# A three-layer decoder step on one core: first batch's state sums, weight preparation and second batch's scan slots rearranged ahead of the loop

**Trace summary.** One profiled execution on the slowest core, in us unless ns is written; L12 is line 12 of the kernel. 1 busy time (PEld: TensorE's weight loads), 2 busy tenths in 40 slices (PEclk: granted clock), 3 DMA queues, 4 the chain that ended last, 5 costly groups with the idle time before them and its releaser, 6 DMA issues.

```text
span 1401.8 us, 28031 instructions
## 1 busy us (share of the span) xinstructions
PE 1302.3 (93%) x8288; PEld 1116.3 (80%) x8288; DVE 1213.2 (87%) x2925; ACT 1017.9 (73%) x2282; POOL 626.2 (45%) x517
## 2 busy tenths in 40 slices
PE   4455999999999999999999999999999999999996
PEld 2223888889898888889898888989888888888885
DVE  3989799999999999999999999999999999895333
ACT  4455778788778788787878788787877887775542
POOL 2454544544454544554555535444545534540100
PEclk9665999999999999999999999999999999999997
DMA  5122111220212111211212111221112111110000
GB/s 187 38 91 67 55 45 62 69 66 31 73 61 71 61 37 65 67 65 38 64 60 71 61 41 61 67 65 50 62 50 71 61 39 61 65 35 1 5 1 8
DMA packets 32843, 78.83 MB, mean 56 GB/s; under 512 B 3824, under 2 KB 15408, under 8 KB 32784
## 3 DMA queue, kind: packets, MB, share of 16 engines
q1 hardware_dynamic: 32336, 77.90, 16.8%
q10 hardware_dynamic: 448, 0.20, 0.1%
HBM read 75.46 MB, written 2.62 MB: 56 GB/s over the span
## 4 chain that ended last, share of the span: by engine, by line
PE 74%; DVE 16%; issue 6%; ACT 2%; DMA 1%; DVEq 0%; POOL 0%; SPq 0%; ACTq 0%; POOLq 0%
PE gb L452 27%; PE st L437 7%; PE st L438 7%; PE st L439 7%; DVE state L974 5%; PE gaps L466 5%; PE fb L507 4%; PE sums L476 4%; DVE state L982 3%; DVE ysum L988 2%; DVE vz L1025 2%; PE mb L636 1%; PE fb L492 1%; PE gaps L518 1%; PE sums L526 1%
## 5 line engine op out<-in xcount | busy, mean ns | idle before, releaser
L452 PE MATMUL gb<-vals,p_t 128*128 128x128 f32 x4096 | 525.3, 276 | 2.8 <-DVE acc L1086 2.4
L452 PEld LDWEIGHTS gb<-vals,p_t 128*128 128x128 f32 x4096 | 503.0, 192 | 28.6 <-issue 12.3
L863 POOL TENSOR_TENSOR db<-dtu,b_all 128x512 f32<-128x512 f32 x256 | 357.9, 1411 | 74.0 <-DVE state L974 63.5
L974 DVE TENSOR_TENSOR_SCAN state<-da,db 128x512 f32<-128x512 f32 x256 | 335.1, 1309 | 13.0 <-POOL db L863 4.1
L679 ACT ACTIVATE p_t<-st 128x512 f32<-128x512 f32 x512 | 301.9, 591 | 35.0 <-PE st L439 34.2
L888 POOL TENSOR_TENSOR q_lo<-q_all,q_hi 96x256 fp32r<-96x256 f32 x128 | 109.0, 852 | 360.6 <-ACT q_all L766 360.6
L437 PE MATMUL st<-q_hi,key_hi 97*128 97x512 f32 x512 | 230.8, 451 | 9.3 <-ACT p_t L679 9.3
L688 ACT ACTIVATE da<-dt,a_neg 128x256 f32<-128x256 f32 (+1 forms) x512 | 229.5, 500 | 1.4 <-POOL dt L901 1.2
L718 ACT ACTIVATE w<-gaps 128x512 f32<-128x512 f32 x256 | 152.8, 597 | 78.4 <-PE gaps L466 78.4
L438 PE MATMUL st<-q_lo,key_hi 97*128 97x512 f32 x512 | 203.3, 397 | 0.0
L439 PE MATMUL st<-q_hi,key_lo 97*128 97x512 f32 x512 | 202.3, 395 | 0.0
(11 more groups left out here) (147 smaller groups left out, 1897.4 us busy)
## 6 DMA issues: line engine op xcount, KB each, us to landing
b_all<-bc_rows SPq DMA_DIRECT2D x64, 512.0 KB, 3.6
c_all<-bc_rows SPq DMA_DIRECT2D x64, 512.0 KB, 4.9
x_t<-in_x_t SPq DMA_DIRECT2D x16, 128.0 KB, 2.0
x_tok<-in_x SPq DMA_DIRECT2D x16, 128.0 KB, 4.6
out<-out_tok SPq DMA_DIRECT2D x16, 128.0 KB, 1.8
w<-in_w SPq DMA_DIRECT2D x2, 512.0 KB, 9.4
p_t<-in_wq_t SPq DMA_DIRECT2D x1, 512.0 KB, 6.1
p_t<-in_wo SPq DMA_DIRECT2D x1, 512.0 KB, 7.5
```

What stands on the lines that cost most here:

```text
L452: m = mm(gb[:, k:k + H], p_t[:, kt, a, 128 * qt:128 * qt + 128], vals[:, kt, 2 * (h // 2) + a, :], start=kt == 0 and k == 0, stop=kt == KT ...
L863: tt(db[:, n % RING], dtu[:, :, :], b_all[:, n % HALF:n % HALF + 1, :].to_broadcast([128, CT, L]), ALU.mult).then_inc(db_ready, 1)
L974: v.tensor_tensor_scan(state[:, :], da[:, n % RING].rearrange("p c t -> p (c t)"), db[:, n % RING].rearrange("p c t -> p (c t)"), 0.0, ALU ...
```

**Old kernel.**

- median of 3 runs: 1404.1 us
- profiled execution, its time: 1403.55 us
- its span: 1401.8 us
- TensorE busy: 1302.3 us (93%)
- VectorE busy: 1213.2 us (87%)
- ScalarE busy: 1017.9 us (73%)
- GpSimd busy: 626.2 us (45%)
- mean granted TensorE clock: 0.962
- TensorE busy in 200 to 280 us: 79.24 of 80 us
- VectorE busy in 200 to 280 us: 74.99 of 80 us
- first scan of batch 0 starts: 31.97 us
- `vals`, `wqk_lo`, `key_lo`, `key_sum`, `key_gap` on VectorE: 45.40 to 50.85 us

**Computes.**

```python
# state-space layer
dA  = exp(dt[..., None] * A);  dBu = (dt * u)[..., None] * Bm[:, :, None, :]
h_t = dA_t * h_{t-1} + dBu_t                    # 16 states n
y   = einsum('lbin,bln->bli', h_seq, Cm) + u * D
y   = (y * silu(gate)) @ out_proj_w.T;  x = layernorm(x + y)
# attention: q = x Wq, k = ctx Wk, v = ctx Wv; softmax over 1024 keys; out Wout + bout
# experts: top 2 of 8 by sigmoid router, square(relu(x W1)) W2
```

**Change tried.** Eight things move; nothing in iterations 1 and later changes its order.

1. Batch 0's state sum goes from VectorE to TensorE: `add_state` is left out, scans alternate between two PSUM tiles, each product is written to a ring of eight tiles (`hc_first`), read one scan later, and TensorE adds it into PSUM with the identity as weights.
2. Batch 1's states are spread anew over the slots of iterations -1 and 0: 1 in slot 7 (three before), then 1, 1, 3, 3, 3, 3 (before: 1, 3, 2, 3, 1, 2).
3. `key_sum`, `key_gap`, `key_lo` and the shifted weights `vals` are made in slots 2 and 4 of iteration -2, `wqk_lo` after `y` of batch 0.
4. TensorE's fold moves to slot 4 of iteration -2, and its waits behind the fold to where the data is used.
5. ScalarE's roundings of the keys and of w1 move to slots 3 and 2 of iteration -2, GpSimd's `w1_lo` to slot 3.
6. Batch 0's last three step operations (`step_w`, `dt`, `dtu`) go from GpSimd to VectorE, and GpSimd's `ysum` start for batch 0 to slot 1 of iteration -1.
7. `ident`, `ctx_t` and `w1` are loaded first and have their own semaphore.
8. Four memsets of constants on VectorE become eighteen smaller ones, so that VectorE's loop begins 14 instructions later in its program than it would.

```diff
+SECOND_SCANS = {(-1, 6): (None, None, 0), (-1, 7): (1, None, None), (0, 0): (2, None, None), (0, 1): (3, None, None), (0, 2): (4, 5, 6), (0, 3): (7, 8, 9), (0, 4): (10, 11, 12), (0, 5): (13, 14, 15)}
+def first_added(h):
+    return [n - 1 for n in SCANS[(h - 1) % HEADS] if n] + [N - 1] * (h == FIRST)
...
+        def hc_first(n):
+            return p_t[:, n % KT, :, :]
...
+            def first_sum(n):
+                pe.wait_ge(hc_ready, n + 1)
+                mm(gb[:, :], ident[:, :], hc_first(n).rearrange("p c t -> p (c t)"), start=n == 0, stop=False).then_inc(ysum_done, 1)
+            def first_skip():
+                pe.wait_ge(skip_ready, 1)
+                mm(gb[:, :], ident[:, :], ysum[:, :, :].rearrange("p c t -> p (c t)"), start=False, stop=True).then_inc(first_summed, 1)
...
+                    if at(i, -2) and h == 4:
+                        fold()
+                    if at(i, -2) and h == 7 or at(i, -1) and h <= FIRST:
+                        for n in first_added(h):
+                            first_sum(n)
+                        if h == FIRST:
+                            first_skip()
                     if at(i, -1) and h < FIRST:
                         for k in value_parts(h):
                             first_values(k)
...
-            ms(key_hi[CD:CD + 1, :].bitcast(F32), -1.0).then_inc(consts_set, 1)
-            ms(key_lo[CD:CD + 1, :].bitcast(F32), 0.0).then_inc(consts_set, 1)
-            ms(q_lo[CD:CD + 1, :, :].bitcast(F32), 0.0).then_inc(consts_set, 1)
-            ms(mx[:, :, :].bitcast(F32), 0.0).then_inc(consts_set, 1)
+            for lo in range(0, KEYS, 256):
+                ms(key_hi[CD:CD + 1, lo:lo + 256].bitcast(F32), -1.0).then_inc(consts_set, 1)
+                ms(key_lo[CD:CD + 1, lo:lo + 256].bitcast(F32), 0.0).then_inc(consts_set, 1)
+            for h in range(HEADS):
+                ms(q_lo[CD:CD + 1, h, :].bitcast(F32), 0.0).then_inc(consts_set, 1)
+            for qt in range(QT):
+                ms(mx[:, qt, :].bitcast(F32), 0.0).then_inc(consts_set, 1)
...
+            def first_steps():
+                dve.wait_ge(step_w_ready, 1)
+                v.tensor_tensor(step_w[:, :, :], step_e[:, :, :], step_w[:, :, :], ALU.subtract).then_inc(step_r_ready, 1)
...
+                v.tensor_tensor(dt[:, :, :], step_s[:, :, :], step_w[:, :, :], ALU.add).then_inc(dt_ready, 1)
...
+                v.tensor_tensor(dtu[:, :, :], dt[:, :, :], u[:, :, :], ALU.mult).then_inc(dtu_ready, 1)
...
             def scan(js, n):
...
-                if due(past := N * js + n):
+                if at(js, 0):
+                    if n >= 2:
+                        dve.wait_ge(hc_ready, n - 1)
+                elif due(past := N * js + n):
                     dve.wait_ge(ysum_done, past)
-                v.tensor_tensor_scan(state[:, :], da[:, n % RING].rearrange("p c t -> p (c t)"),
+                v.tensor_tensor_scan((fb if at(js, 0) and n % 2 else state)[:, :], da[:, n % RING].rearrange("p c t -> p (c t)"),
...
                     def read_part(k):
-                        if valid(jd) and SCANS[h][k] is not None:
-                            read_out(jd, SCANS[h][k])
+                        if at(jd, 0) and ns[k] is not None:
+                            if ns[k]:
+                                read_out(0, ns[k] - 1)
+                            if ns[k] == N - 1:
+                                read_out(0, N - 1)
+                        elif valid(jd) and ns[k] is not None:
+                            read_out(jd, ns[k])
...
+                    if at(i, -2) and h == 2:
+                        key_pairs()
+                    if at(i, -2) and h == 4:
+                        low_keys()
+                        shifted_weights()
...
+                        if at(js, 0):
+                            dve.wait_ge(first_summed, 1)
+                            v.tensor_tensor(y[:, :, :], gb[:, :].rearrange("p (c t) -> p c t", c=CT), gate[:, :, :], ALU.mult).then_inc(y_ready, 1)
+                            low_queries()
```

More of the change, by code:

```diff
@@ L35 @@
 DECAYS = [(5, None, None), (6, 7, 8), (9, 10, None), (11, 12, 13), (14, None, None), (15, None, None), (None, 0, 1), (2, 3, 4)]
+SECOND_SCANS = {(-1, 6): (None, None, 0), (-1, 7): (1, None, None), (0, 0): (2, None, None), (0, 1): (3, None, None), (0, 2): (4, 5, 6), (0, 3): (7, 8, 9), (0, 4): (10, 11, 12), (0, 5): (13, 14, 15)}
+SECOND_DECAYS = {(-1, 6): (None, 0, 1), (-1, 7): (2, None, None), (0, 0): (3, None, None), (0, 1): (4, None, None), (0, 2): (5, 6, 7), (0, 3): (8, 9, 10), (0, 4): (11, 12, 13), (0, 5): (14, 15, None)}
 FIRST = 6
@@ L59, in value_parts, with scans_at, decays_at @@
     return range(2 * KT * h // FIRST, 2 * KT * (h + 1) // FIRST)
+def scans_at(i, h):
+    return SECOND_SCANS.get((i, h), SCANS[h]) if isinstance(i, int) else SCANS[h]
+def decays_at(i, h):
+    return SECOND_DECAYS.get((i, h), DECAYS[h]) if isinstance(i, int) else DECAYS[h]
+def first_added(h):
+    return [n - 1 for n in SCANS[(h - 1) % HEADS] if n] + [N - 1] * (h == FIRST)
 def due(count):
@@ L238, in decoder @@
         front_loaded = sem("front_loaded")
+        keys_loaded = sem("keys_loaded")
         others_loaded = sem("others_loaded")
@@ L293, in decoder @@
         ysum_done = sem("ysum_done")
+        first_summed = sem("first_summed")
         y_ready = sem("y_ready")
@@ L331, in decoder @@
         ]
+        key_loads = [(ident[:, :], d["ident"]), (ctx_t[:, :], d["ctx_t"]), (w1[:, :], d["w1"])]
         other_loads = [
-            (ident[:, :], d["ident"]), (ctx_t[:, :], d["ctx_t"]), (wq_t[:, :, :], d["wq_t"]), (wk_t[:, :, :], d["wk_t"]),
+            (wq_t[:, :, :], d["wq_t"]), (wk_t[:, :, :], d["wk_t"]),
             (wv_t[:, :, :], d["wv_t"]), (wo[:, :, :], d["wo"]), (out_w[:, :, :], d["out_w"]),
@@ L336, in decoder @@
             (router_w[:, :], d["router_w"]), (earlier[:, :, :, :], d["earlier"].partition_broadcast(128)),
-            (w1[:, :], d["w1"]), (w2[:, :, :], d["w2"]),
+            (w2[:, :, :], d["w2"]),
         ]
-        FRONT, OTHERS = 16 * len(front_loads), 16 * len(other_loads)
-        CONSTS = 6
+        FRONT, KEYS_IN, OTHERS = 16 * len(front_loads), 16 * len(key_loads), 16 * len(other_loads)
+        CONSTS = 2 * (KEYS // 256) + HEADS + QT + 2
         x_tok_dram = d["x"].rearrange("b (q p) d -> b p q d", p=128)
@@ L351, in other_weights @@
             def other_weights():
+                for dst, src in key_loads:
+                    sp.dma_start(dst, src).then_inc(keys_loaded, 16)
                 for dst, src in other_loads:
@@ L399, in fold @@
             def fold():
+                pe.wait_ge(keys_loaded, KEYS_IN)
                 pe.wait_ge(others_loaded, OTHERS)
@@ L411, in fold, with folded @@
                         m.then_inc(fold_full, 1)
-                pe.wait_ge(fold_set, 4)
+            def folded():
                 pe.wait_ge(consts_set, CONSTS)
@@ L415, in fold @@
                 pe.wait_ge(ident_r_set, 1)
+            def first_sum(n):
[4 more added lines that the diff above has]
+                mm(gb[:, :], ident[:, :], ysum[:, :, :].rearrange("p c t -> p (c t)"), start=False, stop=True).then_inc(first_summed, 1)
             def first_values(k):
                 kt, half = k // 2, k % 2
+                if k == 0:
+                    pe.wait_ge(fold_set, 4)
                 if k >= 2:
@@ L542, in iteration @@
                         m.then_inc(mb_full, 1)
+                    if at(i, -2) and h == 4:
+                        fold()
+                    if at(i, 0) and h == 0:
+                        folded()
+                    if at(i, -2) and h == 7 or at(i, -1) and h <= FIRST:
[3 more added lines that the diff above has]
+                            first_skip()
                     if at(i, -1) and h < FIRST:
@@ L639, in iteration @@
                         weigh(g, hd, 1, pairs)
-            run_pipeline(pe, iteration, fold)
+            run_pipeline(pe, iteration)
         @block.scalar
@@ L652, in _, with high_keys, high_experts, fold @@
             act.wait_ge(a_neg_set, 1)
-            def fold():
-                act.wait_ge(others_loaded, OTHERS)
+            def high_keys():
                 fn(key_hi[0:CD, :], ctx_t[:, :], ACT.Copy).then_inc(key_hi_set, 1)
                 fn(ident_r[:, :], ident[:, :], ACT.Copy).then_inc(ident_r_set, 1)
+            def high_experts():
+                act.wait_ge(keys_loaded, KEYS_IN)
+                fn(w1_hi[:, :], w1[:, :], ACT.Copy).then_inc(w1_hi_set, 1)
+            def fold():
                 for f in range(2):
@@ L667, in fold @@
                        ACT.Copy).then_inc(fold_set, 1)
-                fn(w1_hi[:, :], w1[:, :], ACT.Copy).then_inc(w1_hi_set, 1)
             def keep_values(k):
@@ L731, in decay_part @@
                     def decay_part(k):
-                        n = DECAYS[h][k]
+                        n = decays_at(i, h)[k]
                         if valid(jd) and n is not None:
@@ L751, in iteration @@
```

(74 more changed lines are left out.)

**Forecast.** TensorE, busy all the time from 140 us, was taken to bound the kernel, so only the start could gain: 16 us (first batch) plus 7 us (second batch) less 1 us for memsets gives 22 us, 1382 us, range 1370 to 1396.

**After the run.** The edit saved 0.74% of the run time.

The changed kernel took 1394.93 us (median of 4 runs, 1393.3 to 1395.15) against 1404.88 us for the kernel before (4 runs): ratio 0.9926, 95% interval 0.9909 to 0.9944. It is 10 us faster; 22 us were forecast.

The account below looks back on a forecast made before the run.

Parts of the forecast that it names:

- 16 x 1.0 = 16 us: Start, batch 0: without the addition and with alternating tiles, each of 16 states takes VectorE about 1.9 us, not 2.9.
- The exchange: Start, batch 0: moving the state sum from VectorE to TensorE was to bring y 11 us forward.
- moved preparation and step operations: Start, before y: vals and key work moved into VectorE's idle time save 4 us, the step operations about 1 us.
- I take 5 us back: Start, TensorE: 17 extra passes of 512 columns overfill the time left, even with some clock rise; 5 us are deducted.
- Net 7 us: Start, batch 1's states: four fewer ahead of the first scores save 11.6 us of VectorE; about 2 us return as wait.
- 30.3 + 11.6 = 41.9 of 40 us: Slots 2 to 5: VectorE's earlier busy time plus four returning states overfills the slots, costing about 2 us of wait.
- Less 1 us for the 14 extra memsets: Constants on VectorE: the 14 extra memsets cost 1 us of the summed gain.
- The strongest way to end slower: VectorE's loop: shifted start or new phase against TensorE costs ten iterations 2.5 us each, about 1407 us; slower, chance 0.05.

**Why the prediction was right in direction and wrong in size.**

The forecast was 1382 us (1370 to 1396) and a gain of 22 us. The time, 1394.9 us, is inside the range, and the direction, the place (the start alone) and the unchanged pace of the loop (78.5 us per iteration both before and after, but for a few longer ones; the forecast called it 80) were right. The gain measured is 10 us, less than half.

The main cause of the measured 10 us is that batch 0's state-space part ends earlier: y, the product of its summed states with the gate, starts at 87.7 us in place of 98.7, because its additions left VectorE and because weight preparation and step operations moved out of its way. With the additions put back on VectorE alone y came at 91.3 us, 7.4 us ahead of the kernel before, and the kernel took 1395.1 us, a ratio of 0.9941 to the kernel before beside 0.9926. By these profiles the larger part is the moved preparation and steps, which were not parted from each other, and the move to TensorE gives 3.5 us at y. Kernels with the same work up to y differ by 4.8 us from first scan to y, so these 3.5 us stand for 1.4 to 6.2.

Two terms of the sum failed. The forecast had y 16 us earlier, and it came 10.9 us earlier: 5 us short. It had 7 us more from batch 1's new slots, and the lead grew by 0.8 us up to batch 1's first pair of heads: 6 us short. Another 3 us went back later (11.7 to 8.5 us of lead). Point by point:

- **A state costs VectorE 1.0 us less, "16 x 1.0 = 16 us", less 5 us for TensorE's passes: this step failed.** The exchange was to bring y 11 us forward and brought 3.5. The moved preparation and step operations, put at 5 us, brought 7.4. With 15 of the additions and 14 of the value tiles cut to 32 of 512 columns, so that TensorE's passes weigh little, y came at 82.9 us, 8.4 us ahead of the kernel with the additions on VectorE, and not 16. Where the rest went can be read from VectorE's time between the first scan and y. Against the kernel with the additions put back its busy time falls by 10.2 us, and its idle time grows by 7.3 us: freed of its own work, it waits for others. The largest waits are 4.0 us for a step operation on ScalarE and 2.4 us for the last additions on TensorE, a hand-over that the sum did not hold. Where nothing holds VectorE, a state takes 2.11 us and not 1.9 (3.4 us over 16 states, an estimate from four of them; the scans there last 1.23 to 1.49 us).
- **"I take 5 us back" for TensorE's 17 extra passes: near in size, by another path, and partly luck.** The forecast counted passes against the time left. But until the end VectorE waits for no addition: three additions hold the value tiles for 4.0 us, ScalarE waits 3.5 us for those tiles, and VectorE waits 4.0 us for a step operation queued behind them on ScalarE. With the value tiles alone cut to 32 columns that wait is 0.5 us. What it costs goes with the clock: the thin passes bring y 4.9 us forward, but in a kernel with all passes whole, whose clock stayed at 2.4 GHz from 50 to 87 us, the three additions took 2.9 us, the wait was 2.2 us, and y came within 1.6 us of the thin one.
- **"Net 7 us" for batch 1's new slots: this step failed too, and by the most.** With the old slots put back the changed kernel took 1390.0 us against 1394.9 (ratios to the kernel before 0.9902 and 0.9926, intervals overlapping), and from y to batch 1's first pair it is 133.6 us with the old slots, 133.5 with the new. The 5.8 us gained ahead of the first scores are given back, 5.6 us, before batch 1's. The forecast added VectorE's work to an average (30.3 + 11.6 = 41.9 of 40 us) and called 1.9 us the whole price. In those 40 us VectorE is then busy 37.8 and TensorE only 35.6; that the added work comes late within its slots is our reading, and was not tested by itself.
- **"Less 1 us for the 14 extra memsets": the mechanism was missed.** The 14 instructions keep VectorE's loop at the place in its program where it was before (instruction 857 in both). With four memsets it starts at 843, fetches 46 more packets of instructions, waits about 7 us at every jump back, and the kernel takes 1458.8 us. So the memsets are worth 64 us, and without them the whole change would have been slower by 4%. The 1 us did not show: with four memsets the first scan came at 30.88 us, with eighteen at 30.78. The strongest way to end slower that the forecast named, a stall of the looped iterations by the shifted start, was thus real, but of 7 us and not 2.5 per iteration, and the memsets are what averts it. The forecast took the loop's start as shifted by 14 instructions against the kernel before; counted out, additions left away and operations added ahead of the loop make up for the 14, and it is not shifted at all.
- **What went back later, and was in no term.** From batch 1's first pair on, five intervals from a pair of heads to the same pair of the next batch are 0.9 to 1.1 us longer than usual, one in the kernel before. In one of them GpSimd's product starts at 443.05 us and VectorE's scan 0.03 us later, and the scan lasts 2.35 us; an iteration on, the scan starts first and lasts 1.23 us. Timelines of both engines after the change, GpSimd first:

```profile
443.05 1.29 POOL L922 TENSOR_TENSOR db<-dtu,b_all 128x512 f32<-128x512 f32 x1 [0.18 <-DMA c_all<-bc_rows]
...
522.97 3.25 POOL L922 TENSOR_TENSOR db<-dtu,b_all 128x512 f32<-128x512 f32 x2 [0.48 <-DMA c_all<-bc_rows]
```

```profile
443.08 2.35 DVE L1053 TENSOR_TENSOR_SCAN state<-da,db 128x512 f32<-128x512 f32 x1
...
522.69 1.23 DVE L1053 TENSOR_TENSOR_SCAN state<-da,db 128x512 f32<-128x512 f32 x1
```

A DMA releases that product, so its start does not follow VectorE's: it was 0.03 us ahead of the scan once and 0.28 us behind it the next time. Two of the five long intervals lie in the looped part, where the variants whose loop did not stall had none to three; whether the changed kernel meets them more often by its design was not tested. The other four were not traced to a scan.

**What to carry to other kernels.**

Work taken off the engine that sets the pace gives back only as much as the next engine in line leaves: here 10.2 us less of busy time brought y 3.5 us forward. Follow each instruction put ahead of others on an in-order engine to who waits behind it, two engines on. Work moved into slots that are full on average was paid for again here, 5.6 of 5.8 us. After any edit ahead of a hardware loop, look at where the loop starts in each engine's program and at the number of instruction packets: a shift of 14 instructions was worth 64 us, six times the measured gain. And before a difference at a mark is given a cause, look at how far kernels with the same work up to that mark lie apart.

**What the runs showed of the hardware.**

- **Loop start.** A VectorE loop of 330 instructions that starts at instruction 857 or 874 of its program jumps back with no visible wait; starting at 843 it waits about 7 us at each jump, and instruction packets come at the jump. Where the limit lies between 843 and 857 was not looked for.
- **Less work, lower clock.** With 15 of 17 additions cut to a sixteenth of their columns the granted clock between 30 and 88 us was 0.68 (in phases at 2.4 and at 1.2 GHz), against 0.79, 0.85 and 0.88 in three kernels with whole additions. Three value tiles took 5.47 us in place of 2.83 in the changed kernel, and TensorE's busy time in that stretch fell by 2.1 us only.
- **Scan against GpSimd.** A scan over two SBUF operands takes 1.23 us alone and 2.35 us when a GpSimd product of 1.29 us has started 0.03 us ahead of it. The Trainium skill, "GPSIMD Engine Reference", section "1. Specifications", lists SBUF interfaces shared with VectorE and contention with VectorE instructions that have two SBUF inputs; these rows agree.
